# Orthogonal factor of a 144x64 matrix: a triangular Newton iteration in place of Gram-Schmidt

## The diff under test

Gram-Schmidt, its GpSimd powers and ScalarE's preparations go. In their place, P'P is formed once (`ng`), scaled by its trace, and 11 steps of a triangular Newton iteration run on 64x64 matrices: TensorE (`na`), a VectorE copy, TensorE (`nb`), and two VectorE operations; a third matmul per step (`ny`) with a ScalarE copy applies the step to P'. One orthogonalization step (`pt`, `pq`, `pu`) follows. The elimination for the signs now starts from the finished factor, and its four VectorE operations of a step are one stage of the planner, where they were four. The signs (`sg`) are no longer multiplied into U, but enter as a per-partition scale of two ScalarE copies of the rotation (`rz`, `rw`).

```diff
+S_NT, S_FAST = 11, 5
...
+TRACE, GROW = 32.0, 1.3
...
-CHAIN = "gb", "g1", "g2", "lu", "l1", "l2", "l3"
+CHAIN = "na", "nb", "lu"
...
-        late = LATE if heads["pe"]["gb"] else float("inf")
+        late = LATE if heads["pe"]["lu"] else float("inf")
...
-                hums = int((now - gap[0] - (HUM[1] if heads["pe"]["pu"] else HUMP)) / HUM[0] / slow)
+                hums = int((now - gap[0] - (HUM[1] if heads["pe"]["lu"] else HUMP)) / HUM[0] / slow)
...
+    put(-60.0, "ng")
+    put(-59.9, "n0")
+    for k in range(S_NT + 1):
+        for j, stage in enumerate(("na", "nb", "ny") if k < S_NT else ("na", "ny")):
+            if (stage, k) != ("na", S_NT):
+                put(-59.0 + 0.1 * k + 0.01 * j, stage, k)
+    for k, stage in enumerate(("pt", "pq", "pu")):
+        put(-53.0 + 0.1 * k, stage)
     for k in range(D):
         s = -50.0 + 0.01 * k
-        for stage in ("gb", "g1", "g2") if k < D - 1 else ("gb",):
-            put(s, stage, k)
-        for stage in ("lx", "lu", "l1", "l2", "l3") if k < D - 1 else ("lx", "lu"):
-            put(s + LU, stage, k)
-        if k % 2:
-            put(s, "gp", k // 2)
-    for k, stage in enumerate(("qn", "pq", "pu")):
-        put(-45.0 + k, stage)
+        put(s + LU, "lu", k)
+    put(-45.0, "sg")
...
-                    e.copy(ZT, bank["ru", i][:, 0:128 * G]).then_inc(SEM["rz"], 1)
+                    e.activation(ZT, bank["ru", i][:, 0:128 * G], ACT.Identity, scale=SGN[:, 1:2]).then_inc(SEM["rz"], 1)
...
+                elif stage == "ng":
+                    w.wait_ge(*at("ng"))
+                    w.wait_ge("d_first", 48)
+                    link(e.tensor_tensor(TN[:, :], bank["ng", i][0:64, 0:D], eye[0:64, 0:D], ALU.mult))
+                    after()
+                    e.tensor_reduce(RN[:, 0:1], TN[:, :], AX.X, ALU.add).then_inc(SEM["ngd"], 1)
+                elif stage == "n0":
...
+                    w.wait_ge(*at("na", k))
+                    e.tensor_copy(TN[:, :], bank["na", i][0:64, 0:D]).then_inc(SEM["nat"], 1)
+                elif stage == "nb":
                     k = i[0]
+                    w.wait_ge(*at("nb", k))
+                    w.wait_ge("d_lf", 16)
+                    if k:
+                        w.wait_ge(*at("ny", k - 1))
+                    e.tensor_tensor(MN[(k + 1) % 2][:, :], bank["nb", i][0:64, 0:D], NW[:, 3 if k < S_FAST else 0, :], ALU.mult).then_inc(SEM["nbm"], 1)
+                    e.tensor_copy(GN[:, :], bank["nb", i][0:64, 0:D]).then_inc(SEM["nbc"], 1)
+                elif stage == "pt":
+                    w.wait_ge(*at("pt"))
+                    e.tensor_copy(QO[:, :, :], bank["pt", i][0:72, 0:2 * D].rearrange("p (h j) -> p h j", h=2)).then_inc(SEM["pte"], 1)
...
+                elif stage == "pq":
+                    w.wait_ge(*at("pq"))
+                    e.tensor_tensor(PW[:, :, :], bank["pq", i][0:64, 0:D].unsqueeze(1).to_broadcast([64, 2, D]),
+                                    NW[:, 0, :].unsqueeze(1).to_broadcast([64, 2, D]), ALU.mult).then_inc(SEM["pqw"], 1)
+                elif stage == "pu":
+                    w.wait_ge(*at("pu"))
+                    w.wait_ge("d_late", 48)
+                    e.scalar_tensor_tensor(LF[:, :], bank["pu", i][:, 0:D], -0.5, EH[:, :], ALU.mult, ALU.add).then_inc(SEM["puf"], 1)
                 elif stage == "lu":
                     k = i[0]
                     c = k - first_col(k)
                     x = bank["lu", i]
                     if k == D - 1:
                         w.wait_ge(*at("lp", k))
-                        e.tensor_scalar(PH[:, k:k + 1], x[0:72, c:c + 1], -0.5, x[0:72, c:c + 1], ALU.is_ge, ALU.add).then_inc(SEM["lf"], 1)
+                        e.tensor_scalar(PH[:, k:k + 1], x[:, c:c + 1], 0.5, x[:, c:c + 1], ALU.is_le, ALU.subtract).then_inc(SEM["lf"], 1)
                         continue
+                    w.wait_ge(*at("lp", k))
+                    e.tensor_scalar(PH[:, k:k + 1], x[:, c:c + 1], 0.5, x[:, c:c + 1], ALU.is_le, ALU.subtract).then_inc(SEM["li"], 1)
+                    w.wait_ge(*at("li", k))
+                    e.reciprocal(LC[:, k % 2, 0:1], PH[:, k:k + 1]).then_inc(SEM["lr"], 1)
+                    w.wait_ge(*at("lr", k))
+                    e.tensor_scalar(LC[:, k % 2, 1:2], LF[:, k:k + 1], LC[:, k % 2, 0:1], None, ALU.mult).then_inc(SEM["lc"], 1)
                     w.wait_ge(*at("lc", k))
-                    e.scalar_tensor_tensor(LF[:, k + 1:D], x[0:64, c + 1:c + D - k], LC[0:64, k % 2, 1:2], LF[:, k + 1:D],
-                                           ALU.mult, ALU.subtract).then_inc(SEM["lf"], 1)
...
+                elif stage == "sg":
                     w.wait_ge(*at("lf", D - 1))
-                    w.wait_ge("d_lf", 48)
-                    link(e.tensor_scalar(SN[:, :], PH[:, :], 0.0, 0.5, ALU.is_ge, ALU.subtract))
-                    link(e.tensor_tensor(IS[:, :], IS[:, :], ALT[:, :], ALU.mult))
+                    w.wait_ge("li", D - 1)
+                    w.wait_ge("d_late", 48)
+                    link(e.tensor_tensor(PH[:, :], PH[:, :], eye2[:, :], ALU.mult))
                     after()
-                    link(e.tensor_tensor(SN[:, :], SN[:, :], IS[:, :], ALU.mult))
+                    link(e.tensor_reduce(SGN[:, 0:1], PH[:, :], AX.X, ALU.add))
                     after()
-                    e.tensor_tensor(QO[:, :, :], AQ[:, :, :], SN[:, :].unsqueeze(1).to_broadcast([72, 2, D]), ALU.mult).then_inc(
-                        SEM["qn"], 1)
-                elif stage == "pq":
-                    w.wait_ge(*at("pq"))
-                    w.wait_ge("d_late", 48)
-                    e.scalar_tensor_tensor(PW[:, :, :], bank["pq", i][0:64, 0:64].unsqueeze(1).to_broadcast([64, 2, D]), -0.5,
-                                           I15[:, :].unsqueeze(1).to_broadcast([64, 2, D]), ALU.mult, ALU.add).then_inc(SEM["pqw"], 1)
+                    link(e.tensor_scalar(SGN[:, 0:1], SGN[:, 0:1], 0.0, 0.5, ALU.is_ge, ALU.subtract))
+                    after()
+                    e.tensor_scalar(SGN[:, 1:2], SGN[:, 0:1], 2.0, None, ALU.mult).then_inc(SEM["sg"], 1)
...
-                elif stage == "gb":
+                elif stage == "ng":
+                    bk = take(stage, i)
+                    w.wait_ge("d_qr", 16)
+                    for h in range(2):
...
                     k = i[0]
                     bk = take(stage, i)
-                    w.wait_ge("d_qr", 16)
+                    w.wait_ge("d_lf", 16)
+                    m = MN[k % 2][:, :]
+                    w.wait_ge(*at("nbm", k))
                     if k:
-                        w.wait_ge(*at("gu", k - 1))
+                        e.matmul(bk[0:64, 0:D], NW[:, 1, :], m, start=True, stop=False)
+                    w.wait_ge(*at("nbc", k))
+                    e.matmul(bk[0:64, 0:D], GN[:, :], m, start=(k == 0), stop=True).then_inc(SEM["na"], 1)
+                elif stage == "nb":
+                    k = i[0]
+                    bk = take(stage, i)
+                    e.matmul(bk[0:64, 0:D], eye[0:64, 0:D], NW[:, 2, :], start=True, stop=False)
+                    w.wait_ge(*at("nat", k))
+                    e.matmul(bk[0:64, 0:D], MN[k % 2][:, :], TN[:, :], start=False, stop=True).then_inc(SEM["nb"], 1)
+                elif stage == "ny":
+                    k = i[0]
+                    bk = take(stage, i)
+                    w.wait_ge("d_lf", 16)
+                    w.wait_ge(*at("nbm", k))
+                    if k:
+                        w.wait_ge(*at("nyc", k - 1))
+                    e.matmul(bk[0:64, 0:C], MN[k % 2][:, :], QOT[:, :], start=True, stop=True).then_inc(SEM["ny"], 1)
+                elif stage == "pt":
+                    bk = take(stage, i)
+                    w.wait_ge(*at("nyc", S_NT))
                     for h in range(2):
-                        c = first_col(k)
-                        ins = e.matmul(bk[0:72, 0:D - c], AQ[:, h, k:k + 1].to_broadcast([72, 72]), AQ[:, h, c:D], start=(h == 0), stop=(h == 1))
-                    ins.then_inc(SEM["gs"], 1)
-                elif stage == "lu":
-                    k = i[0]
-                    bk = take(stage, i)
-                    w.wait_ge("d_lf", 48)
-                    w.wait_ge(*at("lx", k))
-                    if k:
-                        w.wait_ge(*at("lf", k - 1))
-                    c = first_col(k)
-                    e.matmul(bk[0:72, 0:D - c], XN[:, k % NXN, :].to_broadcast([64, 72]), LF[:, c:D], start=True, stop=True).then_inc(SEM["lp"], 1)
+                        ins = e.transpose(bk[0:72, D * h:D * h + D], QOT[:, 72 * h:72 * h + 72], eye[0:64, 0:64])
+                    ins.then_inc(SEM["pt"], 1)
                 elif stage == "pq":
                     bk = take(stage, i)
-                    w.wait_ge(*at("qn"))
+                    e.matmul(bk[0:64, 0:D], eye[0:64, 0:D], NW[:, 2, :], start=True, stop=False)
+                    w.wait_ge(*at("pte"))
                     for h in range(2):
```

(97 more changed lines are left out.)

47 lines of the change are left out of this document (6 added, 41 removed), and 4 rows, old and new, of the table gsc.

## The program it belongs to

```python
U, _ = jnp.linalg.qr(P)                    # P: 144 x 64
R = _rotation(cond, W, b)                  # expm of a skew 64 x 64 matrix per element
z = jnp.einsum('btn,nd->btd', x, U)
z_rot = jnp.einsum('btd,bde->bte', z, R)
x_rot = x + jnp.einsum('btd,nd->btn', z_rot - z, U)
```

## The kernel as it stood

| | |
|---|---|
| time, median of 3 (range) | 378.74 us (373.16 to 379.55) |
| span of the profiled execution, slowest core | 370.3 us |
| spans of the 8 cores | 366.5 to 370.3 us |
| PE busy (the hum matmuls among it) | 353.8 us, 96% |
| DVE busy | 219.6 us, 59% |
| ACT busy | 170.0 us, 46% |
| POOL busy | 79.4 us, 21% |

### Its profile

The page is one execution under the profiler, slowest core; times in us unless marked ns, Lnnn a source line. Parts: engine busy times, 40 slices in busy tenths (PEclk is TensorE's granted clock), DMA queues, the critical chain, the costliest instruction groups (busy, mean ns, idle before and its releaser), DMA issues.

```text
span 370.3 us, 9554 instructions; the slowest of 8 cores (366.5 to 370.3 us)
## 1 busy us (share of the span) xinstructions
PE 353.8 (96%) x3795; PEld 307.2 (83%) x3795; DVE 219.6 (59%) x958; ACT 170.0 (46%) x392; POOL 79.4 (21%) x103
## 2 busy tenths in 40 slices
PE   3999999999999999999999998999999999899995
PEld 3696969997788787888899787787998888799994
DVE  2686884556766786888876158374447357523711
ACT  5143646036324526645441225757262654764631
POOL 2312187401116131242200040012221002012000
PEclk9989995556556888999999999899999698999999
DMA  5856326000000000001131050000000000000000
GB/s 110 187 173 172 123 67 184 5 0 8 0 3 2 3 0 3 2 3 38 57 106 55 2 194 3 0 3 4 0 2 2 2 2 1 2 3 2 16 2 16
DMA packets 10048, 14.35 MB, mean 39 GB/s; under 512 B 2598, under 2 KB 6401, under 8 KB 9876
## 3 DMA queue, kind: packets, MB, share of 16 engines
q1 hardware_dynamic: 10004, 13.74, 13.2%
HBM read 13.43 MB, written 0.31 MB: 37 GB/s over the span
## 4 chain that ended last, share of the span: by engine, by line
PE 70%; issue 16%; DVE 8%; ACT 2%; POOL 1%; SPq 1%; DMA 1%; POOLq 0%; ACTq 0%; DVEq 0%
PE p_S L1722 14%; PE p_B L1708 7%; PE p_B L1901 5%; PE p_B L1858 5%; PE p_B L1714 4%; PE p_B L1911 4%; PE p_B L1722 3%; PE p_S L1804 3%; DVE s_MX L1421 3%; PE p_B L1813 3%; PE p_B L1936 3%; PE p_S L1776 2%; PE p_B L1975 2%; PE p_B L1788 1%; PE p_B L1823 1%
## 5 line engine op out<-in xcount | busy, mean ns | idle before, releaser
L1722 PE MATMUL p_S<-s_eye 128*128 128x128 bf16 x1354 | 97.6, 232 | 6.2 <-DMA s_eye<-in_eye 5.8
L1722 PEld LDWEIGHTS p_S<-s_eye 128*128 128x128 bf16 x1354 | 86.9, 105 | 10.6 <-DMA s_eye<-in_eye 5.8
L1007 POOL TENSOR_TENSOR s_IS<-s_RC,s_halfp 72x2 f32<-72x2 f32 x32 | 22.4, 699 | 106.8 <-DVE s_RC L1588 95.0
L1203 ACT ACTIVATE s_XN<-s_AQ,s_ONE,s_IS 64x1 f32<-64x1 f32 x64 | 23.7, 383 | 40.1 <-PE p_B L1911 38.2
L1421 DVE TENSOR_REDUCE s_MX<-p_S 128x4 f32<-128x512 f32 x48 | 31.0, 680 | 1.8 <-PE p_S L1776 1.6
L1901 PE MATMUL p_B<-s_AQ 72*72 72x17 f32 (+42 forms) x236 | 29.2, 250 | 0.1
L1858 PE MATMUL p_B<-s_pC,s_H 128*128 128x144 f32 (+1 forms) x220 | 29.1, 288 | 0.0
L1175 ACT ACTIVATE s_H<-p_B,s_pC 128x256 f32<-128x256 f32 (+1 forms) x46 | 21.0, 477 | 17.6 <-PE p_B L1708 17.3
L1611 DVE TENSOR_SCALAR s_PH<-p_B 72x1 f32<-72x1 f32 x62 | 13.4, 217 | 24.6 <-PE p_B L1911 24.1
L1858 PEld LDWEIGHTS p_B<-s_pC,s_H 128*128 128x128 f32 (+1 forms) x220 | 27.6, 190 | 0.3 <-issue 0.2
L1125 ACT ACTIVATE s_Pm<-p_S 128x1024 f32<-128x1024 f32 x24 | 24.5, 1025 | 6.5 <-PE p_S L1804 6.3
(11 more groups left out here) (285 smaller groups left out, 701.0 us busy)
## 6 DMA issues: line engine op xcount, KB each, us to landing
s_pC<-in_rotw SPq DMA_DIRECT2D x8, 256.0 KB, 3.6
s_SG<-in_main SPq DMA_DIRECT2D x6, 288.5 KB, 3.1
s_GATE<-gates SPq DMA_DIRECT2D x3, 576.0 KB, 4.0
s_pC<-in_pack SPq DMA_DIRECT2D x1, 1450.0 KB, 6.6
s_SGS<-in_mains SPq DMA_DIRECT2D x6, 180.3 KB, 3.2
s_pC<-in_mod SPq DMA_DIRECT2D x2, 432.0 KB
s_pC<-in_pack SPq DMA_DIRECT2D x2, 362.5 KB, 6.4
s_pC<-in_rott SPq DMA_DIRECT2D x8, 64.0 KB, 4.2
```

Of the source, the lines that this page charges most:

```text
L1203: e.activation(XN[:, k % NXN, :], AQ[0:64, 0, k:k + 1], ACT.Identity, bias=ONE[0:64, k:k + 1], scale=IS[0:64, k:k + 1]).then_inc(SEM["lx"], 1)
L1722: e.matmul(bk[:, 0:128], warm, warm, start=True, stop=True)
```

## Forecast, written ahead of the run

The serial Gram-Schmidt and sign chain was taken as the bound. Newton and products to 43 us, signs to 181, rotation's copy released near 183 instead of about 209, 26 us earlier, a few lost again: 353 us, 80% range 337 to 367.

## Timing with the edit

Change in run time: +4.1%.

The changed kernel takes 393.49 us (median of 4, 390.11 to 393.76); the kernel before, 377.22 us (median of 4) on the same chip. The ratio is 1.0414, 95% interval 1.0248 to 1.0579: slower, where 353 us was forecast. The span of the profiled execution is 392.0 us, against 370.3 us. These spans lie 21.7 us apart and the medians 16.3, in part because the profiled execution of the kernel after is the longest of its four; the mean over the 8 cores is 385.9 us against 368.9, 17.0 apart.

What follows compares the result with a forecast made beforehand.

Steps and rivals of the forecast that it cites:

- the shorter tail: Between last sign and rotation: only four small VectorE operations remain, 1.2 us, against 6.5 us before.
- what bounds the stretch: Before layer 2: the serial Gram-Schmidt and sign chain, about 2.8 us per column, sets its start; layer 0 is done earlier.
- a few us that would be lost again behind the rotation: Behind the rotation: layer 3's weight casts move into layer 2 and layer 0's tail lies closer; a few us come back.
- the sign chain's duration: 64 sign steps from near 43 us: some 45 at about 2.3 us to 147, 19 at 1.8, ending near 181 us.
- Newton at 2.7 us a step, done with its products by 43 us: Before the signs: start at 8 us, 11 Newton steps 30 us, products 5 us, so signs begin near 43 us.
- how far Gram-Schmidt's removal speeds up the columns: Sign columns while layer 0 runs: about 2.3 us each, 1.73 plus waits for busy engines, against about 2.8 before.
- The forecast's strongest way to a slower kernel: Sign steps queued behind layer 0's matmul groups stay at 2.8 us: end at 222 us, time 390 us; slower given 0.04.

## Review

### Why the prediction was wrong

**Main cause.** The change takes two chains that ran side by side and puts them one behind the other. Before, a sign column followed its Gram-Schmidt column from 18.4 us on; now no sign can start until Newton and the products are done, at 85.5 us. The sign columns themselves did get faster, 2.26 us each on average instead of 2.9 (142 us for 63, against 183), but 41 us saved there do not pay for a start 67 us later: the chain ends 26 us later (227.7 instead of 201.5), the shorter tail returns 4.7 us, and the rotation opens 21.6 us later, which is the growth of the profiled span (370.3 to 392.0). Two runs show it: with the signs freed of the wait for the factor and every operation kept, the kernel took 0.9999 of the time before (0.9900 to 1.0098), where the change takes 1.0414; with 6 of 11 Newton steps left out it took 366.0 us, 27.5 less than with all of them.

**Right: what bounds the stretch.** The prediction said that this chain, and not layer 0, sets when layer 2 starts. Layer 0's last update of x starts at 172.96 us, long before the last sign at 227.95. The forecast also named a few us that would be lost again behind the rotation, and left them out of its sum; none were: behind the rotation's first copy the kernel takes 160.9 us, before it took 160.8.

**Right by luck: the sign chain's duration.** Forecast were 138 us for the columns (45 at 2.3 us beside layer 0, 19 at 1.8 behind it); measured were 142: 20 columns at 2.95 us from 85 to 144 us, 20 at 2.0 to 184 us, 24 at 1.83 to the end. The sum came out although the rate beside layer 0 was too low, 2.3 for 2.95: fewer columns ran there, because they started later. The windows of the first VectorE operation of a column (busy us, number of columns, clock, DMA share, GB/s), three of the kernel after and one of the kernel before:

```profile
85.00:144.00 59.00, 4.45 (x20) 0.64 0.01 2
144.00:184.00 40.00, 4.42 (x20) 1.00 0.07 23
184.00:228.00 44.00, 5.14 (x24) 1.00 0.01 2
...
60.00:120.00 60.00, 3.70 (x17) 0.55 0.07 18
```

**Wrong, the step that failed: Newton at 2.7 us a step, done with its products by 43 us.** The first step's matmul came at 16.2 us, not 8; the 11 steps took 59.5 us, not 30; the products 9.8, not 5. That is 42.5 us of the 48.1 by which the rotation opens later than forecast (231.1 for 183), and the measured time lies 40.5 us above the forecast of 353. The mis-sized part is, in the main, the wait in TensorE's order. With other work and hums kept off TensorE until the factor is done, the first matmul came at 9.8 us, a step took 2.26 us in its regular course (2.6 on average), and the signs began at 46.0 us: the forecast had priced an empty TensorE. In the changed kernel a step takes 5.4 (59.5/11). Each of its two trips ends in a place in TensorE's fixed order, behind whatever group layer 0 or the exponential has there: 38.9 of the 59.5 us pass between a VectorE result and the next Newton matmul, up to 4.8 us for one link; with TensorE kept empty these 21 links waited 5.0 us in all. A modulation pair alone (two of layer 0's fp32 matmuls, 1.60 us each) holds TensorE for 3.1 us at the lower clock. The Trainium skill, "Trainium Architecture — The Big Picture", section "Inside one NeuronCore", says that each engine has its own instruction stream and that engines synchronize only through semaphores. The trace agrees: VectorE had a Newton operand ready at 28.33 us, and TensorE, busy without a gap on the groups ahead of it, came to the pair that reads it at 32.65 us.

**Wrong in its price: how far Gram-Schmidt's removal speeds up the columns.** It relieves VectorE (8.66 us busy instead of 23.20 between 26 and 56 us), but beside layer 0 the columns fell only to 2.95 us, not to 2.3. At a granted clock of 0.55 beside layer 0, the kernel before took 3.5 us a column with both chains in it (17 columns from 60 to 120 us). With everything but Newton kept off TensorE until the factor was done, so that the signs then met layer 0 alone, a column took 3.45 us (29 from 60 to 160 us, clock 0.53). This suggests that the queue sets the price of a column there more than what the column itself does. It is not shown cleanly: layer 0 stands at another place in the two stretches, and a chain that runs along is not free, as with signs and Newton side by side a column took 2.8 to 3.1 us on average instead of 2.26.

**Not a remedy: a faster Newton alone.** With TensorE held for Newton the signs started 31 us earlier and ended 2 us earlier; without hums as well, they started 39 us earlier and ended 3 us earlier; the time stayed at 395.6 and 390.6 us. The groups that had stood in front of Newton then stood in front of the signs, and layer 0's second MLP matmuls began at 186.3 and 185.0 us instead of 153.9. So even with Newton done near the forecast's 43 us, the columns' 2.3 us beside layer 0 did not come.

**The forecast's strongest way to a slower kernel** named 390 us, near what came, by sign steps of 2.8 us from 43 us on. In the changed kernel the time came near by luck and the way was another: the steps were faster and their start was later. It is the way that the kernel took with TensorE held for Newton and without hums: signs from 46.0 us, 2.83 us each, end at 224.4, 390.6 us. (Its sum sets the last sign, 222 us, against the opening of the rotation before, 209. Like with like, with the 2 us that the forecast has between the two, it is 15 us later and some 394 us.) And the four VectorE operations that stay together cost nothing that can be measured: as four separate stages the kernel took 1.0419 of the time before.

**Not the clock, in the main.** From 26 to 56 us the granted clock was 0.56 instead of 0.95. Cores of equal clock show that this is not the main cause: at a mean of 0.887 and 0.888 the changed kernel's cores take 383.9 and 382.9 us, those of the kernel before at 0.888 take 368.2 and 368.9, so some 15 us remain at the same mean clock. With the signs freed of the wait, the mean granted clock over all executions and cores was lower than in the changed kernel (0.832 for 0.886) and the mean span still shorter (367.7 us for 384.0).

**Open: the clock's share on the slowest core.** With hums added ahead of the groups with few columns, four cores kept full clock from 26 to 56 us. There Newton's first ten steps took 42.9 us instead of the 57.5 of the changed kernel's slowest core, and the spans were 378.4 to 380.8 us, against 392.0 on that core and at most 370.3 in the kernel before. So some part of the last 11 us on the slowest core may be the clock's. The added matmuls are in these spans, so it was not separated.

### What to carry to other kernels

Before a pipelined pair of chains is replaced by two that run in sequence, add up the start that the second one loses: here 41 us saved in the second chain did not pay for a start 67 us later. A link of a chain that hops between engines can cost more in waits for its place in the other engine's order than in its own operations: here 38.9 of 59.5 us, against 5.0 us for the same links on an empty TensorE. To price such a chain, count its trips and take the trip's price from the loaded stretch in which it will run, not from a quiet one. Nor does it help to clear the way for the first chain alone: what was put off then stood in front of the second.

### What the runs showed of the hardware that was not expected

The cores of one execution differ by 14.4 us with the same program, and the longer spans go with the lower granted clocks. From the view of the cores of the kernel after (span, mean granted clock), the slowest, one between, and the fastest:

```profile
core 1: 392.0 us, clock 0.867
...
core 3: 382.9 us, clock 0.888
...
core 5: 377.6 us, clock 0.908
```

In the kernel before, the clocks lie between 0.884 and 0.897 and the spans between 366.5 and 370.3 us. The metric takes the slowest core, so the wider spread counts in full.

With everything but Newton kept off TensorE and the hums taken out of that stretch, TensorE was busy 7.46 of the first 20 us and 15.58 of the next 20, and the rows give the granted clock as 1.00 there; the matmul records are nevertheless 311 ns long, as at 0.50 elsewhere, and not 218. The Trainium skill, "TensorE: Matmul & The Clock Gate", section "Seeing it yourself", warns that a trace's clock events can be unreliable on trn2; these rows fit that, and the length of a known matmul is a second witness to ask.

With hums on a TensorE that was otherwise held for Newton, the first ten steps took 31.0 us, without them 25.9. In the first case 41 hums (2.46 us, from 18.07 us on) stood between a copy that was done at 18.39 us and the matmuls that waited for it, at 20.46 us.
